# Router logits carried as eight extra columns of the value and attention products

## The diff under test

The gate weights become columns of the matrix by which normed rows are multiplied for values and positions. The value matrix gets eight columns more (`wv` times `wo` times the gate weights), and beside the positions stand eight columns with x times the gate weights themselves, less their mean, for the residual. X is widened to 264 columns: the eight last start as the row's gate product, get the bias part with `shift`, and the attention part with the weighted sum over VO. The second block finds the logits in X and only scales them by the row's `rstd`. Its transposes, products, and copies for logits are gone, as are its own `ident` and `eps_col`. The statistics of the rows after attention are aggregated in the attention block. ScalarE, not GpSimd, takes the high parts of the shared weights, after the exponential of the logits; GpSimd still does the low parts, one half of `sw13` at a time. GpSimd's additions of `shift` wait for the copies of gate columns. A group of scatters waits for those of two groups back, where it waited for the group before. Dummy activations at the end of attention and after the root load tables.

```diff
+NX, TOPK = 8, 2
+XW = D + NX
+PW = 4 + NX
+MW = XW + PW
+VW = 2 * XW + 2
...
-    X = outer.enter_context(nc.sbuf_tensor("X", [P, NT, RW], f32))
+    X = outer.enter_context(nc.sbuf_tensor("X", [P, NT, XW], f32))
...
+                    pool.wait_ge(s_bcol, 32)
+                    for k in range(2):
+                        pool.tensor_copy(bv_all[:, k, :, :], bv_col[:, k, :].unsqueeze(2).to_broadcast([P, KC, P]))\
+                            .then_inc(s_bv, 1)
...
                 def add_shift(tiles):
                     for t in tiles:
-                        pool.tensor_tensor(tile_of(X, b * TB + t), tile_of(X, b * TB + t), shift[:, :], ALU.add)\
+                        pool.tensor_tensor(wide_tile(X, b * TB + t), wide_tile(X, b * TB + t), shift[:, :], ALU.add)\
                             .then_inc(s_xc, 1)
...
                 def group_shift(g):
                     pool.wait_ge(s_T, KC * ((b * GB + g) + 1))
+                    if g < GB - 1:
+                        pool.wait_ge(s_voh, b * TB + g * GT + GT)
+                    else:
+                        pool.wait_ge(s_xg, b + 1)
                     add_shift(range(g * GT, g * GT + GT))
...
                 def value_hi(g, j):
                     t = g * GT + j
                     act.wait_ge(s_vps[j % 2], 2 * (b * GB + g) + j // 2 + 1)
-                    act.activation(VO[:, t, 0:D], V_ps[j][:, 0:D], ACT.Copy, scale=rstd[:, t:t + 1])\
+                    if g < GB - 1:
+                        act.activation(X[:, b * TB + t, D:XW], V_ps[j][:, XW + 4:MW], ACT.Copy)
+                    act.activation(VO[:, t, 0:XW], V_ps[j][:, 0:XW], ACT.Copy, scale=rstd[:, t:t + 1])\
                        .then_inc(s_voh, 1)
...
+                    if t > 0:
+                        aggregate(t - 1)
                     dve.wait_ge(s_rd, b * TB + n + 1)
                     dve.wait_ge(s_xc, t + 1)
-                    dve.scalar_tensor_tensor(out=tile_of(X, t), in0=O_ps[Q % 2][j][:, 0:D], scalar=rden[:, j:j + 1],
-                                             in1=tile_of(X, t), op0=ALU.mult, op1=ALU.add).then_inc(s_x1, 1)
+                    dve.scalar_tensor_tensor(out=wide_tile(X, t), in0=O_ps[Q % 2][j][:, 0:XW], scalar=rden[:, j:j + 1],
+                                             in1=wide_tile(X, t), op0=ALU.mult, op1=ALU.add).then_inc(s_x1, 1)
...
+            for cn in range(KC):
+                for cd in range(KC):
+                    mm = pe.transpose(wo_ps[:, cn * D + cd * P:cn * D + (cd + 1) * P],
+                                      woT_raw[:, cd, cn * P:(cn + 1) * P], ident[:, :])
+            mm.then_inc(s_wot, 1)
...
+            for cd in range(KC):
+                for cn in range(KC):
+                    mm = pe.matmul(wog_ps[:, cd * NX:(cd + 1) * NX], wo_raw[:, cn, cd * P:(cd + 1) * P],
+                                   w3_raw[:, cn, 4:PW], start=(cn == 0), stop=(cn == KC - 1))
+            mm.then_inc(s_wog, 1)
...
             for ci in range(KC):
                 for cd in range(KC):
-                    mm = pe.matmul(M_ps[ci][:, 0:D], wv_raw[:, cd, ci * P:(ci + 1) * P], woT_raw[:, cd, :],
+                    mm = pe.matmul(M_ps[ci][:, D:XW], wv_raw[:, cd, ci * P:(ci + 1) * P], WoG[:, cd, :],
                                    start=(cd == 0), stop=(cd == KC - 1))
                 mm.then_inc(s_Mps, 1)
...
-                        pe.matmul(O_ps[Q % 2][j][:, 0:D + 2], E_hi[:, n % NE, cols], VO[:, kt, 0:D + 2],
+                        pe.matmul(O_ps[Q % 2][j][:, 0:XW + 2], E_hi[:, n % NE, cols], VO[:, kt, 0:XW + 2],
                                   start=(kt == 0), stop=False)
-                        pe.matmul(O_ps[Q % 2][j][:, 0:D], E_hi[:, n % NE, cols], VO[:, kt, D + 2:VW],
+                        pe.matmul(O_ps[Q % 2][j][:, 0:XW], E_hi[:, n % NE, cols], VO[:, kt, XW + 2:VW],
                                   start=False, stop=False)
...
-            pool.wait_ge(s_w, 32)
-            for w, (raw, hi, lo) in enumerate(((sw13_raw, sw13_hi, sw13_lo), (sw2_raw, sw2_hi, sw2_lo))):
-                pool.tensor_copy(hi[:, :, :], raw[:, :, :]).then_inc(s_shi, 1)
-                pool.wait_ge(s_shi, w + 1)
-                pool.tensor_tensor(lo[:, :, :], raw[:, :, :], hi[:, :, :].bitcast(f32), ALU.subtract)\
+            for c in range(KC):
+                pool.wait_ge(s_shi, c + 1)
+                pool.tensor_tensor(sw13_lo[:, c, :], sw13_raw[:, c, :], sw13_hi[:, c, :].bitcast(f32), ALU.subtract)\
                     .then_inc(s_slo, 1)
+            pool.wait_ge(s_shi, KC + 1)
+            pool.tensor_tensor(sw2_lo[:, :, :], sw2_raw[:, :, :], sw2_hi[:, :, :].bitcast(f32), ALU.subtract)\
+                .then_inc(s_slo, 1)
...
-                if t % GT == 0:
-                    pool.wait_ge(s_sc[t // GT - 1], 16 * TOPK * GT)
+                if t % GT == 0 and t >= 2 * GT:
+                    pool.wait_ge(s_sc[t // GT - 2], 16 * TOPK * GT)
...
             act.activation(std[:, :], mv[:, :, 1], ACT.Sqrt, bias=eps_col[:, 0:1]).then_inc(s_std, 1)
-            logits_copy(0, 0)
-            with act.Fori(0, NG // 2 - 1) as k:
-                for v in range(2):
-                    logits_hi(k * 2 + v + 2, v)
-                    logits_copy(k * 2 + v + 1, 1 - v)
-            logits_copy(NG - 1, 1)
+            act.activation(table[:, :], eps_col[:, :], ACT.Exp)
...
+            act.wait_ge(s_r, 3)
+            act.activation(tmp[:, :, :], logit[:, :, :], ACT.Exp).then_inc(s_ex, 1)
             group_hi(0)
-            act.wait_ge(s_r, 5)
-            act.activation(tmp[:, :, :], logit[:, :, :], ACT.Exp).then_inc(s_ex, 1)
+            act.wait_ge(s_w[0], 16)
+            for c in range(KC):
+                act.activation(sw13_hi[:, c, :], sw13_raw[:, c, :], ACT.Copy).then_inc(s_shi, 1)
+            act.wait_ge(s_w[1], 16)
+            act.activation(flat(sw2_hi), flat(sw2_raw), ACT.Copy).then_inc(s_shi, 1)
             act.wait_ge(s_wr, 16 * NX)
             shared(range(HALF))
...
+            done(dve.tensor_tensor(logit[:, :, :], X[:, :, D:XW], over_e(rstd), ALU.mult))
+            done(dve.tensor_reduce(red[:, :], logit[:, :, :], AX.X, ALU.max))
+            done(dve.tensor_tensor(logit[:, :, :], logit[:, :, :], over_e(red), ALU.subtract))
+            group_xn(0)
...
-            logits_transpose(0, 0)
-            pe.wait_ge(s_wlo, 1)
-            logits_transpose(1, 1)
-            for c in range(KC):
-                mm = pe.matmul(gs_ps, ones_f[:, :], gate_raw[:, c, :], start=(c == 0), stop=(c == KC - 1))
-            mm.then_inc(s_gs, 1)
-            logits(0, 0)
-            pe.wait_ge(s_gsum, 1)
-            for G in range(NG - 2):
-                logits_transpose(G + 2, G % 2)
-                logits(G + 1, 1 - G % 2)
-                turn_logits(G % 2)
-            logits(NG - 1, 1)
-            turn_logits(0)
-            pe.wait_ge(s_lc, NG)
-            pe.wait_ge(s_lg, NG)
-            turn_logits(1)
...
             products(0)
             products(1)
 
+            pe.wait_ge(s_slo, 3)
+            pe.wait_ge(s_const, 8)
             pe.wait_ge(s_r, N_CHOSEN)
             rhs = chosen[:, :, :].rearrange("p t e -> p (t e)")
             pe.matmul(C_ps[0][:, 0:NT * NX], before[:, :], rhs, start=True, stop=True)
```

More of the change, by code:

```diff
@@ L28 @@
 NSLOT = NT * TOPK + NX - 1
-N_CHOSEN = 21
+N_CHOSEN = 19
 RW = D + 6
@@ L43, with wide_tile @@
 AX = mybir.AxisListType
+def wide_tile(T, i):
+    return flat(T[:, bass.ds(i, 1), 0:XW])
 def flat(ap):
@@ L64, in attention_and_experts @@
     outer = ExitStack()
-    X = outer.enter_context(nc.sbuf_tensor("X", [P, NT, RW], f32))
+    X = outer.enter_context(nc.sbuf_tensor("X", [P, NT, XW], f32))
     st1 = outer.enter_context(nc.sbuf_tensor("st1", [P, NT, 6], f32))
+    mv1 = outer.enter_context(nc.sbuf_tensor("mv1", [P, NT, 2], f32))
+    ident = outer.enter_context(nc.sbuf_tensor("ident", [P, P], f32))
+    eps_col = outer.enter_context(nc.sbuf_tensor("eps_col", [P, 1], f32))
+    table = outer.enter_context(nc.sbuf_tensor("table", [P, 1], f32))
     with ExitStack() as ctx:
@@ L139, in attention_and_experts @@
             FK = early("FK", [P, TB, P // KR, KR])
+            wo_raw = early("wo_raw", [P, KC, D])
+            bv_all = early("bv_all", [P, 2, KC, P])
+            WoG = early("WoG", [P, KC, NX])
         E_hi = sb("E_hi", [P, NE, 512], f32r)
@@ L145, in attention_and_experts @@
         M_ps = bank[0:2]
-        c_ps, w3_ps, reach_ps = bank[2][:, 0:D], bank[3][:, 0:3], bank[3][:, 4:7]
-        P_ps = bank[4][:, 0:GT * (MW - D)].rearrange("p (t c) -> p t c", t=GT)
+        c_ps, g_ps = bank[2][:, 0:D], bank[2][:, D:XW]
+        w3_ps, reach_ps = bank[3][:, 0:PW], bank[3][:, PW:PW + 3]
+        wo_ps, wog_ps = bank[6], bank[7][:, 0:KC * NX]
+        P_ps = bank[4][:, 0:GT * PW].rearrange("p (t c) -> p t c", t=GT)
         F_ps = bank[4:8]
@@ L161, in attention_and_experts @@
         s_wmv = sem("s_wmv")
+        s_wot = sem("s_wot")
+        s_wor = sem("s_wor")
```

(70 more changed lines are left out.)

175 lines of the change are left out of this document (46 added, 129 removed).

## What the kernel has to compute

```python
def attn(x):                                   # x is layer-normed
    V = x @ wv.T + bv
    pos = x @ w3d.T + b3d
    scores = -pairwise_l2(pos) * scale         # causal mask above the diagonal
    return softmax(scores) @ V @ wo.T + bo     # one attention matrix for all heads
def ffn(xt):                                   # xt is layer-normed
    scores = softmax(xt @ gate_w.T)            # 8 experts
    _, idx = top_k(scores + gate_bias, 2)
    y = sum over e of gate_e * ((silu(xt @ w1[e].T) * (xt @ w3[e].T)) @ w2[e].T)
    z = silu(xt @ sw1.T) * (xt @ sw3.T) @ sw2.T
    return y + z
x = x + attn(layernorm(x))
x = x + ffn(layernorm(x))
```

## The kernel as it stood

| | before |
|---|---|
| median of 3 runs | 607.44 us (603.81 to 608.32) |
| the profiled execution | 603.74 us, span 601.7 us |
| PE busy | 545.9 us (91%) |
| DVE busy | 434.1 us (72%) |
| ACT busy | 327.7 us (54%) |
| POOL busy | 273.8 us (46%) |
| mean granted TensorE clock | 0.969 |

### Profiler output for the unedited kernel

How to read it: one execution, slowest core, us unless ns; L and a number is a source line. 1 busy time by engine, 2 the same in 40 slices (tenths; PEclk the granted TensorE clock), 3 DMA queues, 4 the chain that set the end, 5 groups by cost and what they waited for, 6 DMA issues and landing times.

```text
span 601.7 us, 11532 instructions
## 1 busy us (share of the span) xinstructions
PE 545.9 (91%) x3482; PEld 475.1 (79%) x3482; DVE 434.1 (72%) x1163; ACT 327.7 (54%) x692; POOL 273.8 (46%) x582
## 2 busy tenths in 40 slices
PE   5799999899999889459999997999999999998984
PEld 4785899887789855358888886888888888887864
DVE  4989899689987465877777645766666666665796
ACT  3559996459998055225545322555555555554321
POOL 3257300444600051055667661677777777776000
PEclk9989999999999979859999998999999999999997
DMA  8999400000000085012222222233333333331995
GB/s 267 320 295 80 2 1 2 1 2 0 2 2 1 1 330 195 0 68 76 72 82 89 90 90 80 82 107 107 101 107 107 102 106 106 108 107 62 298 356 186
DMA packets 57130, 63.05 MB, mean 105 GB/s; under 512 B 14736, under 2 KB 50448, under 8 KB 57072
## 3 DMA queue, kind: packets, MB, share of 16 engines
q1 hardware_dynamic: 49216, 43.75, 26.8%
q0 software_dynamic: 6480, 17.90, 8.4%
q10 hardware_dynamic: 1376, 0.66, 0.5%
HBM read 30.64 MB, written 31.65 MB: 104 GB/s over the span
## 4 chain that ended last, share of the span: by engine, by line
PE 56%; DVE 6%; issue 1%; ACT 1%; POOL 0%; DVEq 0%; POOLq 0%
PE bank L1475 16%; PE bank L1477 16%; PE bank L1476 16%; PE bank L1598 3%; PE bank L1614 3%; PE bank L1483 1%; PE bank L1527 1%; DVE YG L1376 1%; DVE h_lo L1405 0%; DVE X L1386 0%; PE bank L1500 0%; DVE mv L1236 0%; DVE hf L1395 0%; DVE X L1368 0%; DVE XN L1239 0%
## 5 line engine op out<-in xcount | busy, mean ns | idle before, releaser
L1091 POOL DMA_INDIRECT slots_in<-X,slot x64 | 69.5, 1086 | 63.3 <-DVE slot L1352 31.1
L1127 POOL DMA_INDIRECT token_out<-YS,to_row x71 | 71.9, 1012 | 48.7 <-DVE back L1442 44.7
L829 PE MATMUL a_bank<-VO,E_hi 128*128 128x258 f32 x272 | 77.9, 286 | 3.8 <-DVE E_lo L652 3.8
L833 PE MATMUL a_bank<-VO,E_lo 128*128 128x258 f32 x272 | 76.9, 283 | 0.0
L831 PE MATMUL a_bank<-VO,E_hi 128*128 128x256 f32 x272 | 76.7, 282 | 0.0
L1431 DVE TENSOR_TENSOR hr<-bank,sr 128x256 f32<-128x256 f32 x71 | 30.2, 425 | 60.9 <-ACT sr L1198 60.9
L1475 PE MATMUL bank<-W_hi,XST_hi 128*128 x142 | 62.4, 440 | 0.5 <-DVE XST_lo L1447 0.5
L1198 ACT ACTIVATE sr<-bank 128x256 f32<-128x256 f32 x71 | 27.3, 385 | 64.5 <-PE bank L1477 62.8
L1477 PE MATMUL bank<-W_hi,XST_lo 128*128 x142 | 57.2, 403 | 0.0
L1172 ACT ACTIVATE h_hi<-hf 128x512 fp32r<-128x512 f32 x32 | 20.2, 632 | 66.9 <-DVE hf L1395 59.2
L1476 PE MATMUL bank<-W_lo,XST_hi 128*128 x142 | 56.6, 399 | 0.0
(11 more groups left out here) (247 smaller groups left out, 1656.6 us busy)
## 6 DMA issues: line engine op xcount, KB each, us to landing
XS<-slots_in SPq DMA_DIRECT2D x71, 131.0 KB
slots_in<-blank SPq DMA_DIRECT2D x7, 1179.0 KB, 15.6
YG<-token_out SPq DMA_DIRECT2D x16, 512.0 KB, 8.8
W_raw<-in_wT_dram SPq DMA_DIRECT2D x8, 768.0 KB, 13.1
X<-in_x_dram SPq DMA_DIRECT2D x8, 512.0 KB, 7.6
out_dram<-X SPq DMA_DIRECT2D x32, 128.0 KB, 2.8
token_out<-YS,to_row POOLq DMA_INDIRECT x71, 2.5
slots_in<-blank SPq DMA_DIRECT2D x1, 1048.0 KB, 15.1
```

The lines of the kernel that those rows point to most:

```text
L829: pe.matmul(O_ps[Q % 2][j][:, 0:D + 2], E_hi[:, n % NE, cols], VO[:, kt, 0:D + 2], start=(kt == 0), stop=False)
L833: mm = pe.matmul(O_ps[Q % 2][j][:, 0:D + 2], E_lo[:, n % NE, cols], VO[:, kt, 0:D + 2], start=False, stop=(kt == qt))
L1091: pool.indirect_dma_start(out=xs, out_offset=bass.IndirectOffsetOnAxis(ap=slot[k][:, t:t + 1], axis=0), in_=X[:, t, :], in_offset=None).th ...
L1127: pool.indirect_dma_start(out=ys, out_offset=bass.IndirectOffsetOnAxis(ap=to_row[:, i:i + 1], axis=0), in_=YS[:, i % NYS, :], in_offset=No ...
```

## Expected

The kernel's end was taken to hang on TensorE in attention's score-times-value part and both shared-expert halves, and on the router between. Sum: 607.4 - 20 (router) + 7 (attention and prologue) = 594 us; 585 to 602 in 8 of 10 cases.

## Timing with the edit

New time over old: 0.9688, so faster.

| | before | after |
|---|---|---|
| median | 607.88 us (603.81 to 609.46) | 588.06 us (587.47 to 589.70) |
| the profiled execution | 603.74 us, span 601.7 | 588.32 us, span 586.5 |
| last attention row's statistics | 209.46 us | 218.01 us |
| first shared product on VectorE (hf) | 260.22 us | 245.63 us |
| from there to the end of the span | 341.5 us | 340.9 us |

The ratio is 0.9688 (95% interval 0.9636 to 0.9740). The executions with a profile differ by 15.4 us, the medians by 19.8 us. In the later comparisons the kernel before took 603.26 to 604.09 us in its executions with a mean granted clock of 0.970 or 0.971 and 608.66 to 609.16 us in those with 0.956 to 0.959. Its profiled execution (0.969) has a mean clock like the former, the profiled one of the changed kernel (0.958) like the latter.

A forecast was written before the change was run, and what follows sets the result against it.

The forecast's parts named there:

- The router: Between attention and the first shared product on VectorE (hf): removing the logit rounds was to gain 20 us.
- the 29 us before the top-k chain: The top-k chain could start near 217 us in place of 246.45, but this would not save 29 us.
- The new end: Counting products behind the first two shared products on TensorE: counts near 233 us, slots near 240.5, hf near 240.
- The start of the shared chunks: First shared products on TensorE need the low weight parts: GpSimd's subtraction, 4.59 us for both halves, ends near 222.
- the chunks themselves: TensorE, idle for 10 us before, does the 24 products at the low clock in some 11 us.
- what follows the counts: From counts to slots: the 8 us from 252.38 to 260.22 us, putting slots near 240.5.
- ScalarE's first Silu: Held by the expert weights, which fill the DMA until about 235 us, but only until 237.
- Attention: Cost added ahead of the router by carrying the logits, 7 us in the sum.
- The eight columns more in 816 attention products: Attention products: 8 columns cost 3.8 ns each, together 3 us.
- The prologue and the first batch's value stage: Prologue's longer weight chain 1 us; value products, wider by 8 or 16 columns, about 1 us.
- The second batch's value stage: GpSimd's residual additions wait for ScalarE's copies, with the diagonals behind them: 2 us.
- The scatters: They move along with what follows hf; their wait two groups back lies off the path.

## Review

### Why the prediction was right, and where its terms were off

The main cause of the gain is the new second block, above all the removal of the logit rounds from it. With the changed kernel's second block behind the old attention, the kernel took 581.65 us against 605.85 beside it, 24.2 us faster; with the logits carried by attention as well it took 589.91 us. So the second block gives 24 us, and carrying costs 8, or about 5 between the executions with the nearest mean clocks (583.38 us at 0.960, 588.23 at 0.959). Within the 24 us, ScalarE's share in splitting the shared weights is worth 4.8 us: with the split wholly on GpSimd the kernel took 594.73 us. In the kernel before, the rounds filled VectorE's time from 214.4 to 239.7 us, in a stretch of 37.0 us that now takes 7.8. Their removal was not measured apart from the statistics moved to attention and the tables loaded early (a table load takes 1.28 us on ScalarE; the one behind the root starts at 219.35 us in the changed kernel).

**Forecast 594 us, measured 588.06, within the range of 585 to 602.** The direction and the balance, a large gain in the router less a smaller loss in attention, came out as forecast. The forecast was 13 us of gain; the two profiled executions differ by 15.4 us and the medians by 19.8. Of the 6 us between forecast and median, the router and attention terms together explain only some 1.5 (3.1 more gained, 1.6 more lost); most of the rest is the 4.4 us by which the medians differ more than the profiled executions.

**The router: forecast 20 us gained, measured 23.1 us** (50.76 us from the last row's statistics to the first shared product on VectorE, now 27.62). The forecast said that not all of the 29 us before the top-k chain could be had, and that was right: that chain starts 29.2 us sooner in relation to attention's end (37.0 us after it, now 7.8), and hf, the first shared product on VectorE, only 23.1. The new end is the one named, the products that count tokens, which stand behind the first two shared chunks on TensorE. Taking GpSimd's subtractions away moved the start of the first of those chunks from 13.1 us behind attention's last statistics to 9.1 us, and the stretch shrank by 3.0 us; giving GpSimd the whole split back made it 4.9 us longer.

**Two terms of the router were mis-sized, both too large.** The start of the shared chunks was nearly right: 13.1 us after attention's last statistics, where 12.5 had been forecast (222 us against 209.46). The larger miss is the chunks themselves: their 24 products were forecast at the low clock throughout, in some 11 us, and ran in 8.1 us (231.08 to 239.15), since the clock came back halfway (products 0.43 us apart up to 236.36 us, then 0.23). In none of the seven profiles with this second block did they all run at the low clock: after waits of 2.6 to 12.5 us the products were 0.43 us apart for some 3 to 6 us, then 0.23. The other is what follows the counts: forecast 8 us, measured 6.4 (239.27 to 245.63). The 8 us were read off the old schedule, where the counts came early and four steps on the weights, which don't need them, still stood between them and their use on VectorE, from 252.63 to 254.25 us:

```profile
252.63 0.42 DVE L1328 TENSOR_REDUCE X<-tmp 128x32 f32<-128x256 f32 x1
...
254.00 0.22 DVE L1329 TENSOR_TENSOR X<-X 128x32 f32<-128x32 f32 x1
254.25 0.42 DVE L1332 COPY total<-bank 128x256 f32<-128x256 f32 x1
```

In the new schedule the counts come late and those steps are done by then. The expert weights also came earlier than forecast: ScalarE's first Silu, forecast to be held until 237 us, started at 242.31, which is 233.8 once the 8.6 us of later attention are taken off.

**Not foreseen: VectorE slowed by GpSimd.** Three steps of the top-k chain took 2.57, 2.44 and 2.02 us in place of 0.42 while GpSimd subtracted; without GpSimd's work they took 0.42 each. The 5.8 us cost little, because the counts were late too: VectorE still had to wait 0.35 us for them. With GpSimd's subtractions gone, the slow steps and the late start of the chunks went together, and the expert weights' transfer set hf. Three ends thus lie within some 3 us of each other.

**Attention: forecast 7 us lost, measured 8.6 us** (209.46 to 218.01). The eight columns more in 816 attention products were forecast at 3 us and cost 2.0 us, 0.98 in each batch (from its first distance product to the second batch's first value product, 77.17 to 78.15, and to the last row's statistics, 74.52 to 75.50). The prologue and the first batch's value stage cost 2.2 us (first distance product 38.78, now 40.97), near the forecast, but not for its reason alone: from 17 to 42 us the mean clock was 0.93 before and 0.86 in the changed kernel, and in a kernel with the same attention code (only the scatters' wait put back) it was 0.93 and the first distance product came at 39.12 us. So most of the 2.2 goes with the clock. The second batch's value stage cost 4.4 us, where about 2 were forecast, because GpSimd masks the diagonal tiles only after its additions to the residual. The additions did harm, but not through the masking: they were put off until they met VectorE's four small steps before the distance products, which took 0.67 to 0.81 us in place of 0.18 to 0.22. With the last of these additions moved behind the masking of the first eight diagonal tiles the steps took 0.2 us, the stage 21.59 us in place of 23.4 to 24.0, and the kernel 585.98 us, 3.4 us less than the one beside it with the early additions. That about 2 us were forecast and about 2 found here is luck.

**Most of the rest of that stage is a lapse of TensorE's clock, whose cause is open.** Of the 2.6 us left with the additions so moved (21.59 us against 18.99), the clock's 0.66 over the 5 us from 119 to 124 us accounts for some 1.7 us, by estimate. All six profiles of kernels that carry the logits show a mean clock of 0.50 to 0.72 in the stretch from 119 to 122 us; the two without (the kernel before, and the old attention with the new second block) show full clock (1.00) in the whole stage. TensorE had waited 2.0 us just before the stage in all eight. But those two profiles are also of executions with few lapses in all (mean clock 0.969 and 0.968), so what the carrying has to do with it isn't shown.

**Why the medians differ by more than the profiles: the rows were read in an execution with a high mean clock.** The sum started from the median of the kernel before, but its terms came from an execution of 603.74 us at 0.969. The kernel before took 603.3 to 604.1 us at a mean clock of 0.970 or 0.971 and 608.7 to 609.2 us at 0.956 to 0.959. The changed kernel had 0.956 to 0.962 in all of its first runs. Against executions of the kernel before at 0.961 or 0.962 (605.65 to 608.39 us), its own at 0.962 (587.47 and 587.79 us) gain some 18 to 21 us. So a comparison of the two profiles may count as loss what a typical execution of the kernel before would have lost to the clock as well. The executions of the kernel before on one chip had mean clocks of 0.959 to 0.970, and times up to 5.7 us apart.

**The scatters** were rightly put off the path: with the old wait one group back the kernel took 589.37 us, a ratio of 0.9724 to the kernel before against 0.9727. The last scatter, 12.2 us later, was over before the load of the first slot tiles began at 347.31 us, 4.0 us ahead of VectorE's first work on them.

### What to carry to other kernels

A round of small products behind a stage that multiplies the same rows can ride on it as a few columns: here 24 us of a serial stage, with the split moved to ScalarE, against 5 to 8 us spread over the stage before. Ask then which ends take over, and count only what really depends on each: here the counts, VectorE's chain and a weight transfer lay within 3 us, and one of them had to be helped (the split by ScalarE, 4.8 us) for the whole gain to show. When a wait puts off a side engine's work, look at what it now runs beside. Where the mean clock differs between executions, compare executions with the same mean clock, and don't take the rows of one profiled execution for those of the median.

### What the runs showed of the hardware

- GpSimd's additions, subtractions and copies held up VectorE's steps on SBUF. A comparison or product of two SBUF operands of 128x256 took 2.02 to 2.57 us beside GpSimd's subtractions of about 2.4 us, 4.15 us beside one of 4.54 us and 1.99 us beside a copy of 1.91 us, and 0.42 us without (each of the six steps that took some 2 us or more ended some 0.3 us after the GpSimd instruction beside it). An addition of 128x12 took 0.65 us beside GpSimd's additions and 0.17 us without. A reduction in the midst of the subtractions kept its 0.42 us, and subtractions of 128x512 with one operand in PSUM (the kernel before) took 0.69 us beside GpSimd's subtraction as without it. A cast, a subtraction and two copies of 32 to 64 elements took 0.67 to 0.81 us beside GpSimd's additions of 0.75 us, and 0.18 to 0.22 us without. So a small step can pay as much as the GpSimd instruction that it meets.
- The times of one kernel spread over nearly 1%, with the mean granted clock: on one chip 603.26 us at 0.970 and 608.93 us at 0.959.
- TensorE's clock fell to the low level (0.50) soon after a wait of 2.0 us in six profiles (0.50 to 0.72 from 119 to 122 us) and not after the same wait in two (1.00); and once, at 134 us of the changed kernel's first profile (0.50 from 134 to 137 us), with TensorE busy for all of the 10 us before.
